# Self-attention on one core: another order of TensorE's groups, and of two steps on VectorE

### What does this kernel compute?

```python
def _attn(x, ctx, wq, wk, wv, wo, bo, dq, dk, dv, dw):      # h1 = _ln(x), ctx = h1, 16 heads of 16
    q, k, v = x @ wq, ctx @ wk, ctx @ wv                     # per head
    sim = einsum('bhid,bhjd->bhij', _fq(q, dq), _fq(k, dk)) * SCALE
    attn = softmax(sim)
    out = einsum('bhij,bhjd->bhid', _fq(attn, dw), _fq(v, dv))
    return out @ wo + bo                                     # + x outside
```

### What was edited?

On TensorE the groups of a step stand in another order, and the two base matmuls of each half of `o_ps`, so far ahead of `weigh` 0 and 2, stand together ahead of `weigh` 0; in steady state the tiling changes 20 times a step in place of 26. On VectorE `normalise` moves ahead of `reciprocals`. No operation is added or dropped.

```diff
+                def weigh_base(t, j):
+                    hold(pe, s["o_lo_out"], t)
+                    pe.wait_ge(s["v_flat_out"], t + 1)
+                    for m in range(KT):
+                        for tt in range(TT):
+                            nc.tensor.matmul(o_ps[:, m, :], v_flat[:, j % 4, tt, m * P:(m + 1) * P], minus_base[:],
+                                             start=m == 0 and tt == 0, stop=False, skip_group_check=True)
+
                 def weigh(t, j, pair):
                     if pair == 0:
-                        hold(pe, s["o_lo_out"], t)
                         pe.wait_ge(s["v16_out"], 2 * (t + 1))
-                        pe.wait_ge(s["v_flat_out"], t + 1)
-                    if pair % 2 == 0:
-                        m = pair // 2
-                        for tt in range(TT):
-                            nc.tensor.matmul(o_ps[:, m, :], v_flat[:, j % 4, tt, m * P:(m + 1) * P], minus_base[:],
-                                             start=tt == 0, stop=False, skip_group_check=True)
...
                         scores(t, j, 4)
+                        sums(t, j, 0)
                     if quant:
                         spread(t - 1, j - 1, 2)
                     if prep:
                         project_v(t + 1, j + 1, 1)
                     if cur:
-                        sums(t, j, 0)
                         scores(t, j, 5)
                     if turned:
                         turn_z(t + 2, j + 2)
                     if quant:
                         spread(t - 1, j - 1, 3)
+                        weigh_base(t - 1, j - 1)
                         weigh(t - 1, j - 1, 0)
                     if cur:
+                        sums(t, j, 1)
                         scores(t, j, 6)
                     if quant:
                         spread(t - 1, j - 1, 4)
-                    if cur:
-                        sums(t, j, 1)
+                    if done:
+                        project_o(t - 2, j - 2, 0)
                     if quant:
                         spread(t - 1, j - 1, 5)
-                    if done:
-                        project_o(t - 2, j - 2, 0)
                     if cur:
                         scores(t, j, 7)
+                        sums(t, j, 2)
+                    if quant:
+                        weigh(t - 1, j - 1, 1)
                     if done:
                         project_o(t - 2, j - 2, 1)
                     if quant:
                         spread(t - 1, j - 1, 6)
-                    if cur:
-                        sums(t, j, 2)
-                    if quant:
-                        weigh(t - 1, j - 1, 1)
                         spread(t - 1, j - 1, 7)
...
                     if real(t - 3):
                         residual(t - 3, j - 3)
+                    if turned:
+                        normalise(t + 2, j + 2)
                     if quant:
                         reciprocals(t - 1, j - 1)
                     if done:
                         quantise(t - 2, j - 2, 6)
                         quantise(t - 2, j - 2, 7)
-                    if turned:
-                        normalise(t + 2, j + 2)
```

### Where does the old version spend its time?

One profiled execution on the slowest core, in us unless ns is written; L12 is line 12 of the kernel. 1 busy time (PEld: TensorE's weight loads), 2 busy tenths in 40 slices (PEclk: granted clock), 3 DMA queues, 4 the chain that ended last, 5 costly groups with the idle time before them and its releaser, 6 DMA issues. The chain is left out here.

```text
span 3380.6 us, 86763 instructions
## 1 busy us (share of the span) xinstructions
PE 3137.8 (93%) x32972; PEld 2135.0 (63%) x32972; DVE 2497.6 (74%) x4971; ACT 2030.7 (60%) x3683; POOL 1540.5 (46%) x1843
## 2 busy tenths in 40 slices
PE   4999999999998499999998399999999999999996
PEld 3666666666665377777776356666666666666664
DVE  4999999999997477787786366666666666666652
ACT  3888888888885366666665045444444554455543
POOL 4777777777775455555564012222222222222211
PEclk9999999999998799999999599999999999999996
DMA  1111111111110211111111200000000000000000
GB/s 50 36 33 33 37 36 33 33 40 33 33 34 20 63 52 59 59 55 56 59 59 42 73 26 23 30 30 30 30 30 30 30 30 30 24 30 24 17 14 26
DMA packets 81481, 125.11 MB, mean 37 GB/s; under 512 B 16471, under 2 KB 31404, under 8 KB 80684
## 3 DMA queue, kind: packets, MB, share of 16 engines
q1 hardware_dynamic: 81068, 119.55, 10.9%
HBM read 69.19 MB, written 50.33 MB: 35 GB/s over the span
## 5 line engine op out<-in xcount | busy, mean ns | idle before, releaser
L569 ACT ACTIVATE a_e<-a_scores_ps,a_score_mul 128x1024 f32<-128x1024 f32 x512 | 576.2, 1125 | 151.8 <-PE a_scores_ps L400 139.4
L681 DVE TENSOR_TENSOR a_p<-a_e,a_spread_ps 128x1024 uint8<-128x1024 f32 x512 | 598.2, 1211 | 21.5 <-PE a_spread_ps L427 14.5
L757 POOL TENSOR_TENSOR a_folded<-a_e 128x512 f32<-128x512 f32 x384 | 484.2, 1287 | 5.0 <-ACT a_e L569 3.7
L1747 ACT ACTIVATE ff_gate<-ff_g_ps,ff_bias_g 128x512 f32<-128x512 f32 x256 | 176.0, 687 | 472.2 <-PE ff_g_ps L242 469.9
L1806 DVE SCALAR_TENSOR_TENSOR ff_u<-ff_a_ps,ff_bias_a,ff_gate 128x512 f32<-128x512 f32 x256 | 191.3, 747 | 363.1 <-PE ff_a_ps L242 268.1
L1099 ACT ACTIVATE a_e<-a_scores_ps,a_score_mul 128x512 f32<-128x512 f32 x320 | 215.3, 693 | 134.4 <-PE a_scores_ps L1009 134.3
L1213 DVE TENSOR_TENSOR a_p<-a_e,a_spread_ps 128x512 uint8<-128x512 f32 x320 | 214.1, 687 | 94.5 <-PE a_spread_ps L1031 94.4
L242 PE MATMUL ff_out_ps<-ff_w_hi,ff_u_hi 128*128 128x256 f16 x1024 | 280.7, 274 | 0.0
L242 PE MATMUL ff_out_ps<-ff_w_lo,ff_u_hi 128*128 128x256 f16 x1024 | 280.3, 274 | 0.0
L242 PE MATMUL ff_out_ps<-ff_w_hi,ff_u_lo 128*128 128x256 f16 x1024 | 280.3, 274 | 0.0
L2046 POOL TENSOR_TENSOR ff_rstd<-ff_var_eps,l_half_power 128x4 f32<-128x4 f32 x32 | 32.3, 1010 | 442.1 <-DVE ff_var_eps L1792 442.1
(11 more groups left out here) (322 smaller groups left out, 8754.8 us busy)
## 6 DMA issues: line engine op xcount, KB each, us to landing
a_xs<-x_dram SPq DMA_DIRECT2D x64, 256.0 KB, 2.8
x<-a_y SPq DMA_DIRECT2D x64, 256.0 KB, 2.6
a_x_ring<-x SPq DMA_DIRECT2D x64, 256.0 KB, 2.7
x<-a_x_ring SPq DMA_DIRECT2D x64, 256.0 KB, 2.7
ff_x<-x SPq DMA_DIRECT2D x32, 512.0 KB, 3.6
out_dram<-ff_z_wide SPq DMA_DIRECT2D x32, 512.0 KB, 2.8
a_ctx<-ctx_dram SPq DMA_DIRECT2D x64, 77.0 KB
ff_ctx<-ctx_dram SPq DMA_DIRECT2D x32, 154.0 KB
```

The lines of the kernel that those rows point to most:

```text
L569: nc.scalar.activation(e[:, j % 2, u], scores_ps, ACT.Exp, scale=score_mul[:, 0:1]).then_inc(s["exp_out"], 1)
L681: nc.vector.tensor_tensor(p_bytes[u], e[:, j % 2, u], spread_ps[u % 2][:].unsqueeze(2).to_broadcast([P, HU, TT, N]), ALU.mult).then_inc(s[ ...
L757: nc.gpsimd.tensor_tensor(folded[:, u], e[:, j % 2, u, :, 0], e[:, j % 2, u, :, 1], ALU.add).then_inc(s["fold_out"], 1)
L1747: nc.scalar.activation(gate[:, f % 2], g_ps[f % 2][:], ACT.Gelu, bias=bias_g[:, f:f + 1], scale=1.0 / (SZ * SW)).then_inc(s["gate_out"], 1)
```

### What were the times without the change?

| what | value |
|---|---|
| time, median of 3 (lowest to highest) | 3383.92 us (3381.97 to 3386.95) |
| profiled execution, time / span | 3382.38 us / 3380.6 us |
| busy from 160 to 260 us: TensorE / VectorE / ScalarE / GpSimd | 98.70 / 97.22 / 85.46 / 75.24 us |
| granted TensorE clock in that stretch | 1.00 (2.4 GHz) |
| one batch, from reciprocal to reciprocal | 16.00 us (517.40 to 533.40) |
| GpSimd, `rstd` of that batch | starts 516.59, 0.73 us |
| VectorE, residual of that batch | starts 516.46, 0.75 us |
| TensorE, `spread` of unit 2, `sums` of pair 0 | start 523.77, 524.76 |
| ScalarE, exponential of unit 5 | starts 525.98 |

### What happened to the run time?

Change in run time: +0.69%.

The kernel became slower: median 3410.24 us (3399.30 to 3411.31, five runs) against 3383.92 us (3379.67 to 3387.66, five runs); ratio 1.0069, 95% interval 1.0051 to 1.0087. The forecast was 3400 us; the measured median lies 0.24 us above the top of its range.

The account below looks back on a forecast made before the run. The loop joining TensorE and VectorE was taken as the bound: their gains become waits, 0.27 us of delay passes, giving 16.27 us a batch against 16.00; over about 60 batches 16 us more, 3400 us, range 3366 to 3410 us.

Parts of the forecast that it names:

- The reciprocal starts 0.65 us later: VectorE: with z ahead of it after rstd, the reciprocal starts near 518.05 in place of 517.40, 0.65 us later.
- z falls to about 0.73 us in the place where GpSimd is idle: VectorE: z, 1.88 us beside GpSimd's folding, takes 0.73 us in GpSimd's idle time after rstd.
- The sums miss their place for want of the fold: TensorE: sums of pair 0 must start by 523.77, but the second fold ends near 524.1; they start 0.4 us late.
- From zt_lo to the next reciprocal there is no slack: VectorE: from zt_lo it runs without a gap through quantising, moments, rstd and z to the next reciprocal, closing the loop.
- The delay reaches zt_lo through exponential 5 and zt_hi, which absorb 0.13 of 0.4 us: Scores 5 to zt_lo: of 0.4 us delay about 0.13 is absorbed at exponential 5; 0.27 us passes through zt_hi.
- TensorE gains 0.6 us a batch by six fewer changes: TensorE: a change of tiling costs about 0.1 us, so six fewer save 0.6 us a batch.
- VectorE gains 1.15 us by the quicker z: VectorE: z in GpSimd's idle time takes 0.73 us instead of 1.88, a gain of 1.15 us.
- The prediction's other way out: Folds or zt_hi early enough: VectorE's own loop, about 15.6 us, sets the pace, near 3360 us; chance of faster 0.25.

### Why was the prediction right in its direction and short in its size?

The main cause of the loss: TensorE's sums of pair 0 were moved ahead of a spread and half of a projection, while VectorE's z was moved ahead of the reciprocal, on which the folds that these sums need depend. The sums then wait 0.73 us a batch for GpSimd's second fold, and the loop reciprocal, split, two folds, sums, scores 5, turning of z, spread 3, quantise 3, moments, z, reciprocal sets 16.36 us a batch in place of 16.00 (spread and quantise are numbered by the unit of two heads, sums by the pair of units). With these sums alone put back, and the rest of the change kept, the period was 15.73 us and the kernel took 3366.23 us, ratio 0.9952 to the kernel before, where the whole change gives 1.0069.

Point by point:

- *The reciprocal starts 0.65 us later.* Held: it starts 1.67 us after var_eps, VectorE's last step of the moments, where it was 1.05 us, 0.62 us more.
- *z falls to about 0.73 us in the place where GpSimd is idle.* Held: 0.74 us where it was 1.88; GpSimd's six folds also went from 7.60 to 7.42 us. The Trainium skill, page "SBUF — State Buffer", section "SBUF: two separate sides", says that VectorE (in a 2-port performance mode, or with two inputs in SBUF) and GpSimd take a shared pair of ports by an exclusive lock, and that the one that starts later blocks. The trace agrees as far as it goes: beside the split and the folds the same instruction took 0.94 us, beside an idle GpSimd 0.37; no run here shows whether z runs in that mode.
- *The sums miss their place for want of the fold.* Held: TensorE idles 0.73 us ahead of them, and the trace names the fold as what ends this. From the fold to the sums it is about 0.17 us, an estimate from the folds' start and mean length (513.91 + 2 x 7.42 / 6 to 516.55), where 0.1 was allowed.
- *From zt_lo to the next reciprocal there is no slack.* Held: 4.63 us to var_eps, where it was 4.64, and 1.67 us to the reciprocal, with VectorE idle for 0.15 us only, for GpSimd's rstd, which is in the loop.
- *The delay reaches zt_lo through exponential 5 and zt_hi, which absorb 0.13 of 0.4 us.* This is the step that failed. The delay itself was well sized: counted from var_eps, scores 5 start after 9.36 us (525.12 to 534.48) where it was 8.98 (516.35 to 525.33), 0.38 us more. But nothing of it is absorbed: from scores 5 to zt_lo it is 2.38 us before (525.33 to 527.71) and 2.37 after (518.12 to 520.49). Exponential 5 does start sooner behind its scores, as forecast, and zt_hi is then ready 0.26 us before zt_lo starts, so that way is not the last. The delay goes over TensorE's own order instead: scores 5, turning of z, spread 3, and then quantise 3, which starts 0.42 us after spread 3. The kernel before had the same distance there (526.15 to 526.57), so this way had no slack before the change either. With spread 2 moved ahead of the sums, so that it no longer waited for the fold, the period was still 16.14 us, and quantise 3 showed an idle 0.46 us for spread 3. In the change itself the way over spread 2, quantise 2 and o_lo ends at nearly the same time, so the two are not told apart there. VectorE's waits stand ahead of quantise 0 (1.08 us) and quantise 2 (0.54 us), and not ahead of zt_lo. So the loop grew by 0.36 us and not 0.27: 60 batches give 21.6 us and not 16. The medians differ by 26.3 us, the profiled spans by 23.3.
- *TensorE gains 0.6 us a batch by six fewer changes.* Mis-sized: counted in the traces the tiling changes 25 times a step before and 20 after, five fewer and not six, so 0.5 us at the same price. And it is no gain of the kernel in full: with the sums put back, 20 changes are left and the batch is 0.27 us shorter than before, the quicker z included. There the scores of units 1 and 7 start at 525.05 and 521.04 us, 0.06 us after the exponential of the unit before (523.88 + 1.11 and 519.87 + 1.11), where they stood 0.36 us behind it for unit 1 in the kernel before (517.92 against 516.45 + 1.11). What TensorE saves there, it waits in part for the one scores tile. The Trainium skill, page "TensorEngine Tiling (Array Packing)", section "Key Properties", says that a change of tiling mode drains the engine; the trace agrees in that it shows a gap: scores start 0.20 us after the last projection matmul where projection matmuls start every 0.11 us.
- *VectorE gains 1.15 us by the quicker z.* True for its busy time, and worth nothing by itself: with z moved alone the period stayed at 16.00 us (3386.66 us, ratio 1.0010) and VectorE waited 1.32 us for spread 0. VectorE at 97 us busy of 100 looked like a limit, yet z was not on the path. The prediction's other way out, a faster kernel whose pace VectorE's own loop through the reciprocal, the split and the spread sets at about 15.6 us, is near what the kernel reaches when the sums are put back (15.73 us); that this loop sets it there is not shown.

TensorE's new order alone, with the reciprocal ahead of z, gave 3378.32 us (ratio 0.9983), z's new place alone 1.0010; together they give 1.0069. The two parts do not add up: both spend the one slack between the second fold and the sums of pair 0, about 1.3 us in the kernel before (523.43, an estimate, to 524.76).

It stays open which wait ends last in the 15.73 us of the kernel with the sums put back; the chain from spread 0 over quantise 0 to 2 and o_lo to the base matmuls takes 4.58 us there (529.19 to 533.77) and 4.57 in the kernel before, and may be on it, but no run shortened it.

### What carries over to other kernels?

Before a group is moved ahead on one engine, and a step is pushed back on another, look for data that goes from the second to the first: the slack between its arrival and its use is spent only once, and two moves that are each harmless can close a loop that is longer than the period. Add up such a loop from starts in the trace, over the real order of each engine's queue: a wait is handed on by whatever stands behind it in the same queue, here a spread behind scores and a transpose, and not only by the data's own chain. A busy share near 100% doesn't show that an engine sets the pace; what each idle gap waits for, and whether the distance between two groups stays the same when the suspected work is shortened, does.

### What was not expected of the hardware?

Little of the hardware itself surprised. A z instruction (128x256 fp32) took 0.94 us beside GpSimd's split and folds and 0.37 us with GpSimd idle, a factor of 2.5. And VectorE's freed time turned into waiting: with z moved ahead of the reciprocal and nothing else changed, z took 1.14 us less, VectorE waited 1.32 us for spread 0, and the period did not change.
